# A fused transformer stack: chunks of the cross-attentions' projections prepared ahead of the seams between stages

## The edit

- The parts list of the last half gets new parts: `cx` (ScalarE rounds the context to its high part), `cw` (GpSimd splits the first weights and makes the context's low part, which VectorE made before), and `kp`, `kh`, `kl` 0 to 3 (TensorE, ScalarE and VectorE make the first four chunks).
- The nine ahead chunks get an order of their own, `SEAM`: seven chunks of keys and values, of which four are made between the last RWKV parts and three directly behind them, and then the two of queries behind the norm. For the second attention the seven are made in the last turn of the first one, by `SEAM_CHUNKS`, with its weights loaded and split there too.
- The bias logits are made as 16 rows (one for each head) by 512 columns with the folded key as the fixed operand, get their constant as ScalarE's bias, and are then turned by eight transposes.
- The last turn of the second attention places its value and output products one tile later (`last_turn`). The last MLP's weights are loaded once the last chunk is made.
- The mask row and the row it is multiplied with in the first block become 128 rows, all but the first zero. The arena's buffers are laid out anew, so that the early chunks' buffers don't touch the last RWKV half.

```diff
@@ -113,7 +113,13 @@
             lo, hi = (len(groups) * x // (2 * STEPS) for x in (k, k + 1))
             out.append(((r, h, k), [y for x in groups[lo:hi] for y in x]))
         out.append(((r, h, 2 * STEPS), []))
-    return out + [(None, x) for x in after_steps(1, 1)]
+
+
+    between = {"g2": ["cx", "cw"], "wo": ["kp0", "kp1"], "n2b": ["kh0", "kh1", "kl0", "kl1"], "n2c": ["kp2", "kp3"],
+               "shift0": ["kh2", "kl2", "kh3", "kl3"]}
+    for x in after_steps(1, 1):
+        out += [(None, x)] + [(None, [(n, 1, 1)]) for n in between.get(x[-1][0], ())]
+    return out
 
 
...
@@ -131,6 +137,12 @@
            7: [("k", 3), ("v", 2)]})
 TURN = [[c for n in sorted(x) for c in x[n]] for x in CHUNKS]
 AHEAD = TURN[1]
+
+
+SEAM_CHUNKS = {0: [("k", 0)], 2: [("k", 1)], 3: [("k", 2)], 4: [("v", 0)], 5: [("k", 3)], 6: [("v", 1)], 7: [None, ("v", 2)]}
+SEAM = [c for n in sorted(SEAM_CHUNKS) for c in SEAM_CHUNKS[n] if c] + [c for c in AHEAD if c[0] == "q"]
+N_SEAM = sum(c[0] != "q" for c in SEAM)
+EARLY = 4
 PAIR3 = len(TURN[0]) + len(TURN[1])
 NC3 = H3 // 2 * PAIR3
...
@@ -446,9 +476,10 @@
     N_CTX = CT * B
 
     def turn_chunks(n, p, last):
-
         if last and p:
-            return []
+            at = sum(len([c for c in SEAM_CHUNKS.get(k, ()) if c]) for k in range(n))
+            x = SEAM_CHUNKS.get(n, ())
+            return [None if c is None else (at + len([y for y in x[:k] if y]), c) for k, c in enumerate(x)]
         at = sum(len(CHUNKS[p].get(k, ())) for k in range(n))
         return [(at + k, c) for k, c in enumerate(CHUNKS[p].get(n, ()))]
...
@@ -533,43 +564,46 @@
                 sp.wait_ge(a_bvp, 4)
                 sp.dma_start(CTXT, d["ctxT"]).then_inc(ld_ctx, 16)
 
-                for h in range(2):
-                    sp.wait_ge(r_x[h], 2 * NT)
+                sp.wait_ge(r_x[0], 2 * NT)
...
+                    if a == 0:
+                        load_wp(0, 0)
+                        load_wv(0, 0)
+                        load_wo(0, 0)
...
+                    if a == 0:
+                        sp.wait_ge(a_w, H3)
+                        load_wp(1, 0)
                     sp.wait_ge(a_wo, a * H3 + H3 - 1)
-                    load_wo(H3 - 1)
+                    load_wo(a, H3 - 1)
                     if a == 0:
-
-                        sp.wait_ge(a_w, H3)
-                        sp.wait_ge(a_wo, H3)
                         sp.wait_ge(a_wv, H3 // 2)
-                sp.wait_ge(a_x, 2 * NT)
+                        load_wv(1, 0)
+
+                sp.wait_ge(a_pj, 2 * NC3)
                 sp.dma_start(W1_3, d["w1_3"]).then_inc(ld_mlp[1], 16)
                 sp.dma_start(W2_3, d["w2_3"]).then_inc(ld_mlp[1], 16)
...
@@ -774,7 +808,7 @@
                     pe.wait_ge(a_g, 2 * a + 1)
                     for ct in range(CT):
                         pe.transpose(PS[:, 1, ct * P:(ct + 1) * P], KEY_SUM[:, ct * P:(ct + 1) * P], IDENT)
-                    mm(PS[0:32, 1, E:E + H3], ONES32[:, :], QK[a], start=True, stop=True).then_inc(a_gp, 1)
+                    mm(PS[0:H3, 1, E:E + 32], QK[a], ONES32[:, :], start=True, stop=True).then_inc(a_gp, 1)
 
...
+
+            def early_chunk(k):
+                if k == 0:
+
+                    pe.wait_ge(r_x[0], 2 * NT)
+                    pe.wait_ge(a_w, 1)
+                what, part = SEAM[k]
+                if what == "v":
+                    pe.wait_ge(a_wv, 1)
+                pe.wait_ge(a_cs, 2 * (part + 1) if what == "k" else 2 * B)
+                chunk(k, 0, what, part, 1)
+
             def rwkv_part(name, r, h):
                 H = HALVES[h]
-                if name in ("n1c", "n2c"):
+                if name[:2] == "kp" and stop >= 3:
+                    early_chunk(int(name[2]))
+                elif name in ("n1c", "n2c"):
                     rwkv_norm(r, h, 0 if name == "n1c" else 1)
                 elif name == "z":
                     rwkv_z(r, h)
...
@@ -966,42 +1039,18 @@
                         rwkv_part(*part)
 
             def cross(a):
+                if a == 0:
+                    for k in range(EARLY, N_SEAM):
+                        early_chunk(k)
+
+                    pe.wait_ge(a_lo, N_SEAM)
                 norm_transposes(1 + a, XH3)
                 if a == 0:
-
-                    pe.wait_ge(a_cs, 1)
                     pe.wait_ge(a_bv, 4)
...
 
+                def last_turn(i, p):
+
+                    H = i * 2 + (p + a * H3)
+                    for n in range(NT):
+                        if n + 2 < NT:
+                            scores(n + 2, i, p)
+                        if n == 0:
+                            by_values(B - 1, i, 0, H - 1)
+                        elif n % 2 and n > 1:
+                            by_values((n - 3) // 2, i, p, H)
+                        transposes(n, H)
+                        if n == 1:
+                            out_product(B - 1, H - 1, 0)
+                        elif n % 2 == 0 and n > 2:
+                            out_product((n - 4) // 2, H, p)
+                    out_product(B - 2, H, p)
+                    by_values(B - 1, i, p, H)
+                    out_product(B - 1, H, p)
...
 
 
+
+                for half in range(2):
+                    pe.wait_ge(n_out, 4 * (1 + a) + 2 * half + 2)
+                    for ct in range(CT):
+                        last = mm(PS[0:H3, 5 + half, :], GL[a][:, ct, :], HTF[:, ct, half * HALF:(half + 1) * HALF], start=ct == 0, stop=ct == CT - 1)
+                    last.then_inc(a_ltp, 1)
                 pe.wait_ge(a_w, a * H3 + 1)
                 pe.wait_ge(a_wv, a * (H3 // 2) + 1)
                 pe.wait_ge(a_hs, a + 1)
-                for c, (what, part) in enumerate(AHEAD):
-                    chunk(a * NC3 + c, 0, what, part)
-
+                for c, (what, part) in list(enumerate(SEAM))[N_SEAM:]:
+                    chunk(a * NC3 + c, 0, what, part, 2)
+
+
+                pe.wait_ge(a_lt, 2 * a + 2)
                 for i in range(NT):
-                    for ct in range(CT):
-                        mm(PS[:, 6, i * H3:(i + 1) * H3], HTF[:, ct, i * P:(i + 1) * P], GL[a][:, ct, :], start=ct == 0, stop=False)
...
@@ -1100,6 +1175,9 @@
                     if i % 4 == 3:
                         last.then_inc(a_pbt, 1)
                 pe.wait_ge(a_pbe, 2 * (a + 1))
+                if a == 0:
+
+                    pe.wait_ge(a_lo, NC3 + SEAM.index(("k", 3)) + 1)
                 for i in range(NT):
                     last = mm(PS[:, 2 + i // 2, (i % 2) * E:(i % 2 + 1) * E], PBT[:, i * P:(i + 1) * P], BV[a], start=True, stop=True)
...
 
-                dve.tensor_copy(MASK_ROWS_R, MASK_ROWS)
-                dve.tensor_scalar(MASKB, MASKI, 0.0, NEG, ALU.is_equal, ALU.mult).then_inc(p_mask, 1)
+
+                chain.link(dve.memset(MASK_ROWS_R.bitcast(F32), 0.0))
+                chain.link(dve.memset(MASKB.bitcast(F32), 0.0))
+                chain.wait()
+                dve.tensor_copy(MASK_ROWS_R[0:1], MASK_ROWS)
...
+            def low(count, p, what, part, seam=0):
+                dve.wait_ge(a_hi, count + (N_CTX + 1))
+                bank = PS[:, chunk_bank(what, part, p, seam), :]
+                high, dst = chunk_out(what, part)
+                if what == "v":
+                    ins = dve.tensor_tensor(dst, bank.rearrange("p (k n) -> p k n", k=2), high.bitcast(F32), ALU.subtract)
+                else:
+                    ins = dve.scalar_tensor_tensor(dst, bank, WB[p][:, WHICH[what]:WHICH[what] + 1], high.bitcast(F32),
+                                                   ALU.add, ALU.subtract)
+                ins.then_inc(a_lo, 1)
...
                 if a == 0:
-                    for ct in range(CT):
-                        for k in range(B):
-                            cols = slice(k * TC, (k + 1) * TC)
-                            dve.wait_ge(a_hi, 4 * ct + k + 1)
-                            ins = dve.tensor_tensor(CS3[1][:, ct, cols], CTXT[:, ct, cols], CS3[0][:, ct, cols].bitcast(F32), ALU.subtract)
-                    ins.then_inc(a_cs, 1)
+                    for k in range(EARLY, N_SEAM):
+                        low(k, 0, *SEAM[k], 1)
...
+            def high(count, p, what, part, seam=0):
+                act.wait_ge(a_pj, count + 1)
+                dst = chunk_out(what, part)[0]
+                bank = PS[:, chunk_bank(what, part, p, seam), :]
+                if what == "v":
+                    ins = A(dst, bank.rearrange("p (k n) -> p k n", k=2), ACT.Copy)
+                else:
+                    ins = A(dst, bank, ACT.Identity, bias=WB[p][:, WHICH[what]:WHICH[what] + 1])
+                ins.then_inc(a_hi, 1)
...
+                elif name == "cx" and stop >= 3:
+                    act.wait_ge(ld_ctx, 16)
+
+                    act.wait_ge(r_x[0], 2 * NT)
+                    for k in range(B):
+                        for ct in range(CT):
```

(92 more changed lines are left out.)

280 lines of the change are left out of this document (152 added, 128 removed).

## The computation

```python
def _cross_attention(q_in, kv_in, wq, bq, wk, bk, wv, bv, wo, bo, bias_k, bias_v):
    qh = (q_in @ wq + bq).reshape(b, q_len, H, K)
    kh = (kv_in @ wk + bk).reshape(b, t, H, K)
    vh = (kv_in @ wv + bv).reshape(b, t, H, K)
    kh = jnp.concatenate([kh, jnp.broadcast_to(bias_k, (b, 1, H, K))], axis=1)
    vh = jnp.concatenate([vh, jnp.broadcast_to(bias_v, (b, 1, H, K))], axis=1)
    logits = jnp.einsum('bqhk,bthk->bhqt', qh, kh) / jnp.sqrt(K)
    weights = jax.nn.softmax(logits, axis=-1)
    ctx = jnp.einsum('bhqt,bthk->bqhk', weights, vh).reshape(b, q_len, H * K)
    return ctx @ wo + bo
...
x = _L0_xattn_ref(ctx, x, mask, ...)        # masked attention + MLP
x = _L1_xattn_ref(x, ctx, ...)              # RWKV
x = _L2_xattn_ref(x, ctx, ...)              # RWKV
# _L3: h = LN(x); x = x + cross(h, ctx, weights 1); h = LN(x); x = x + cross(h, ctx, weights 2)
#      x = x + gelu(LN(x) @ w_fc1 + b_fc1) @ w_fc2 + b_fc2
```

## Where the time went without the edit

| | before |
|---|---|
| median of 3 runs | 2037.18 us (2032.7 to 2040.3) |
| the profiled execution's own time | 2034.81 us |
| its span | 2032.8 us |
| TensorE matmul busy | 1836.6 us (90%) |
| VectorE / ScalarE / GpSimd busy | 1398.5 / 947.3 / 530.8 us |
| mean granted TensorE clock | 0.956 |

### One profiled run, no edit

One profiled execution on the slowest core, in us unless ns is written; L12 is line 12 of the kernel. 1 busy time (PEld: TensorE's weight loads), 2 busy tenths in 40 slices (PEclk: granted clock), 3 DMA queues, 4 the chain that ended last, 5 costly groups with the idle time before them and its releaser, 6 DMA issues.

```text
span 2032.8 us, 30885 instructions
## 1 busy us (share of the span) xinstructions
PE 1836.6 (90%) x10128; PEld 1387.4 (68%) x10128; DVE 1398.5 (69%) x3122; ACT 947.3 (47%) x2039; POOL 530.8 (26%) x960
## 2 busy tenths in 40 slices
PE   7898998889887976699999999987999999999979
PEld 4555555633434334589888898875898889888846
DVE  6665772258777793478888787875687888878740
ACT  2544563222323323355555565553455555555531
POOL 3000001002311230143434334322333343434210
PEclk9988999989998997699999999997999999999979
DMA  3000002110200020100000000000000000000010
GB/s 137 14 3 17 1 4 101 54 49 0 83 0 1 0 84 0 32 9 22 21 13 21 8 21 13 10 14 19 9 22 14 21 12 16 21 13 11 1 42 21
DMA packets 18505, 48.40 MB, mean 24 GB/s; under 512 B 2292, under 2 KB 8823, under 8 KB 16631
## 3 DMA queue, kind: packets, MB, share of 16 engines
q1 hardware_dynamic: 18424, 47.34, 7.0%
HBM read 46.22 MB, written 1.05 MB: 23 GB/s over the span
## 4 chain that ended last, share of the span: by engine, by line
PE 51%; DVE 6%; issue 3%; ACT 3%; DVEq 0%; ACTq 0%
PE psum L980 40%; PE psum L1017 5%; PE psum L606 1%; PE psum L614 1%; ACT arena L1720 1%; DVE a_probs_low L1469 1%; DVE small L1418 1%; PE psum L937 1%; PE psum L1081 1%; DVE x_by_token L1443 0%; DVE arena L1152 0%; PE psum L1104 0%; PE psum L593 0%; PE psum L1082 0%; DVE small L1430 0%
## 5 line engine op out<-in xcount | busy, mean ns | idle before, releaser
L1814 POOL TENSOR_TENSOR arena<-arena,small 128x32 f32<-128x32 f32 x256 | 61.3, 239 | 705.3 <-DVE small L1430 705.3
L1720 ACT ACTIVATE arena<-psum,small 128x512 f32<-128x512 f32 x256 | 175.7, 686 | 133.9 <-DVE small L1424 131.4
L980 PE MATMUL psum<-a_probs_high,a_values_high 128*128 128x256 f32 x512 | 146.9, 287 | 36.5 <-issue 21.7
L1469 DVE TENSOR_TENSOR a_probs_low<-psum,a_probs_high 128x512 fp32r<-128x512 f32 x256 | 176.3, 689 | 1.6 <-ACT a_probs_high L1744 1.6
L1418 DVE TENSOR_REDUCE small<-psum 128x1 f32<-128x512 f32 x256 | 174.5, 682 | 3.7 <-PE psum L980 3.7
L1815 POOL TENSOR_SCALAR arena<-arena,small 128x480 f32<-128x480 f32 x256 | 171.0, 668 | 0.0
L1711 ACT ACTIVATE a_keys_high<-psum,arena 128x512 fp32r<-128x512 f32 x128 | 88.1, 688 | 162.5 <-PE psum L980 162.5
L1017 PE MATMUL psum<-selections,arena 128*128 128x128 f32 x1024 | 154.7, 274 | 0.0
L1905 POOL TENSOR_TENSOR arena<-arena 128x512 f32<-128x512 f32 x64 | 80.1, 1253 | 285.7 <-DVE arena L1260 218.5
L1744 ACT ACTIVATE a_probs_high<-psum 128x512 fp32r<-128x512 f32 x256 | 151.7, 593 | 3.0 <-PE psum L1017 1.5
L980 PE MATMUL psum<-a_value_weights_high,ctx_high 128*128 128x256 f32 x512 | 145.3, 284 | 0.4 <-DVE a_queries_low L1399 0.3
(11 more groups left out here) (258 smaller groups left out, 4994.8 us busy)
## 6 DMA issues: line engine op xcount, KB each, us to landing
arena<-in_wp SPq DMA_DIRECT2D x32, 257.0 KB, 2.7
arena<-in_w SPq DMA_DIRECT2D x4, 1024.0 KB, 6.1
ctx_by_channel<-in_wqt SPq DMA_DIRECT2D x2, 2048.0 KB, 11.3
ctx_by_channel<-in_wof SPq DMA_DIRECT2D x2, 2048.0 KB, 8.0
arena<-in_wo SPq DMA_DIRECT2D x32, 128.0 KB, 2.0
arena<-in_wv SPq DMA_DIRECT2D x16, 256.0 KB, 2.8
rwkv_weights<-in_rw SPq DMA_DIRECT2D x1, 3040.0 KB, 9.9
arena<-in_rw SPq DMA_DIRECT2D x1, 3040.0 KB, 9.9
```

The costliest lines, as they stand in the source:

```text
L980: ins = mm(out, x[u], y[v], start=k == 0 and j == 0, stop=k == len(lhsTs) - 1 and j == len(PARTS) - 1)
L1469: dve.tensor_tensor(PT3[n // 2 % 2][1][:, :, cols], PS[:, T_BANKS[n % 2], :].rearrange("p (k n) -> p k n", k=KT3), PT3[n // 2 % 2][0][:, : ...
L1720: A(P3[:, n % 4, :], PS[:, n % 2, :], ACT.Exp, bias=small(1, n, p), scale=SCALE3, accum_out=small(2, n, p)).then_inc(a_exp, 1)
```

## On the chip

The edit saved 2.9% of the run time.

| | before | after |
|---|---|---|
| median | 2036.86 us (4 runs, 2032.7 to 2040.3) | 1977.42 us (4 runs, 1975.69 to 1980.51) |
| ratio of after to before | | 0.9711, 95% interval 0.9689 to 0.9733 |
| the profiled execution's own time | 2034.81 us | 1975.69 us |
| span of the profile | 2032.8 us | 1973.9 us |
| mean granted clock | 0.956 | 0.97 |

The kernel is 59.4 us faster, about twice the 30.5 us that were forecast. The profile's windows, cut at events that both traces have, tell where. In all views PE is TensorE, PEld its weight loads, DVE VectorE, ACT ScalarE and POOL GpSimd. The kernel after, stretch by stretch: length, busy us of TensorE's products and weight loads, VectorE, ScalarE, GpSimd, granted clock, DMA share, GB/s.

A forecast was written before the change was run, and what follows sets the result against it. TensorE was taken to bound the kernel in the recurrent pairs of phases and the heads, but not at the seams. Savings of 15 + 12.5 + 3 = 30.5 us off 2037.2 gave 2006.5 us, in 1996 to 2019.

The forecast's parts named there:

- Queries, bias logits and transposes at the seams: Both seams: 10 us in place of 26.8 at the first, 17 saved; 9 in place of 24.3 at the second, 15 saved.
- The mask product: First block: making the mask product full height, together with the earlier loads, gives about nothing.
- The seven chunks in the last turn: Last turn of the first attention: most of the chunks' 10 us fills TensorE's idle time, and 2.5 us is paid.
- The early work in the recurrent tail: Recurrent tail: GpSimd's context split running beside VectorE costs 3 us, although TensorE is busy only 29.98 of 50 us.
- Three late chunks ahead of the norm, less the context's split: First seam: late chunks, their halves and a table load cost 5 us; VectorE loses 5.84 us of context split.
- The rearranged last turn of the second attention: Last turn of the second attention, with the same idle share of TensorE: rearranging it saves 3 us.
- The strongest way to the other side: Early chunks awaiting GpSimd's split delay the recurrent half 30 us, last turn pays fully: about 2050 us; slower given 0.03.

## Looking back

### Why the prediction was wrong: right stages, terms too small, and one left out

The forecast was 2006.5 us, in 1996 to 2019; measured were 1977.42 us, against 2036.86 before: 59.4 us saved, not 30.5. The direction was right and no stage got much slower; the range was missed on its low side.

The main cause of the measured time is that the two seams (from the last sums of rows to an attention's first scores) give 43.6 us by the traces (46.0 to 21.8 and 34.2 to 14.8 us), since of what stood between the split of the normalised rows and the first scores (nine chunks and 24 small bias products) two query chunks and eight small transposes are left. With the bias logits alone put back by token the seams take 31.7 and 22.2 us: so 26.3 us come from the moved chunks and 17.3 from the bias logits' new form and place. The rest: the mask's height in the first block (8.4 us by its own run), the rearranged last turn, and small differences along the heads.

- **Queries, bias logits and transposes at the seams: the term that missed by most.** The prediction put 10 us for these at the first seam and 9 at the second. From the first query product to the first scores it is 4.8 us at both, where from the first chunk product it had been 26.8 and 24.3: 41.4 us saved by this, not 32. What the step missed is where the head-major bias product stands: ahead of the query chunks, in the 4 us in which TensorE had waited for the rows' low part. Its 4.35 us cost next to nothing there (the queries start 0.4 us after the low part is ready), and they end with TensorE at the higher of its two clock levels (granted clock 1.00): the query products take 0.39 us each, where the first products behind the wait took 0.63 before (0.51). With that product put behind the queries the seams were 5.6 and 5.2 us longer, and with the bias logits by token 9.9 and 7.4 us longer.
- **The mask product was taken to be worth nothing.** That was the step that failed outright. The kernel before with this part alone took 2028.18 us, 8.4 less than before (ratio 0.9957, 0.994 to 0.9973). The 32 products with one row stood among products with 128 rows, and the weight load of each and of its successor did not run beside the product before; from the start of the product ahead to that of the product behind it took 0.75 us at the higher clock with one row, 0.74 with 64 rows and 0.46 with 128. By the starts of the 32 products about 6 of the 9.7 us gained between the first and the last are shorter steps like these, and 3.6 are two stretches at the lower clock level that lasted about 3 us each in place of 10. With 64 rows nothing was gained (ratio 1.0003, 0.9994 to 1.0013). The trace of the kernel before had it, a wait of 0.36 us of the weight load ahead of a mask product, and the prediction did not count it. The Trainium skill, in "TensorE: Matmul & The Clock Gate", Part 3, The mechanism, says that weight loads overlap running products "only when row_grp differs" (row_grp is its name for the strips of 32 rows that an instruction uses); here the loads overlap where both have all 128 rows and wait where the rows differ, and the measurement decides. The same section also names a background weight buffer into which loads can run ahead; the loads of equal height would agree with that.
- **The seven chunks in the last turn** were to cost 2.5 us, since TensorE was busy 29.3 of 40 us there. They cost nothing: 29.9 us from the turn's first transpose to its end before, 29.6 after. That turn goes at 7.3 us for two tiles with and without chunks, so it is not TensorE that sets its pace. That the chain scores, largest, exponential, reciprocal, scaling, transpose does is our reading of the waits; no run changes the chain to test it. Put in one block behind the turn's last tile, the same chunks made the kernel 11.8 us slower (1989.22 us).
- **The early work in the recurrent tail** was to cost 3 us and cost 0.9 (from the last product of the recurrence to the last sums, 40.3 to 41.2 us). The mechanism was right: GpSimd's context split lasts 10.96 us, and a pair of VectorE's operations beside it took 3.31 us in place of 1.41; four others, beside GpSimd's splits of weights that follow, took 2.66 in place of 1.38. What it left out is that the chunks in TensorE's waits keep its clock up: the first eight channel-mix products of that half took 3.70 us, and 6.41 (granted clock 0.57) with the four chunks moved behind the recurrent parts, which made the kernel 9.1 us slower (1986.56 us).
- **Three late chunks ahead of the norm, less the context's split** were reckoned at 5 less 5.84 us; from the last sums of rows to the first product that needs them split it is 17.2 us, not 19.5, so 2.3 saved. Right within 1.5 us.
- **The rearranged last turn of the second attention** was to give 3 us and gave 1.4 (29.7 to 28.3 us). This term was too large; no run has this part alone.
- **The strongest way to the other side**, the recurrent half held up by 30 us behind chunks that wait for the context's split, did not happen: TensorE's longest idle stretch there is the 8.2 us ahead of the output product, 1.9 us more than before. Its "about 2050 us" is not what its terms give: 30 us more and the last turn's other 7.5 us on top of 2006.5 make 2044.

Against the forecast, 9.4 us more came from the seams' products, 8.4 from the mask, 2.8 from the last turn's chunks, 2.1 from the recurrent tail and 1.5 from the stretch ahead of the norm, less 1.6 for the rearranged turn: 22.6 of the 28.9 us. The other 6 lie in stretches that were not rearranged. About 2 of them are in the first block: the profile after has 326.1 us there, and the kernel before with 128 mask rows 328.2, which runs at a granted clock of 0.51 from 41.0 to 44.4 us, where the profile after has 1.00. Why TensorE's clock falls in such a place in one kernel and not in another stays open. So does about half of the 10 us by which the kernel with the bias logits by token was slower than its seams say; 5.7 of them lie in two stretches that begin with 8 to 10 us at a lower granted clock (0.50 to 0.52, against 0.83 and 1.00).

### What to carry to other kernels

Look for the operand that each piece of work truly waits for, and move everything else into waits of a stretch that another chain sets the pace of, in pieces of a tile, not in a block: here about 10 us of products were free in pieces and cost 11.8 us in a block. Work put into the wait right ahead of a burst of products can pay twice, for itself and for the clock that the burst then runs at. A product with one row among products with 128 rows is not a cheap one: try it with the rows of its neighbours, filled with zeros.

### What the runs showed of the hardware

- TensorE's weight load did not run beside the product before it where the two had different numbers of rows (1 or 64 beside 128), and did with 128 beside 128: starts 0.32 and 0.42 us apart in place of 0.23 for products of 512 columns. In the recurrent blocks 64 beside 64 and 32 beside 32 cost no more than 128 beside 128 (0.43 us), a change of rows 0.09 us more. With 128 rows for the 32 mask products the kernel was 8.4 us faster, its shorter stretches at the lower clock level included.
- With GpSimd at operations on tensors in SBUF, 0.6 to 1.37 us each, two groups of VectorE's operations from SBUF took about twice their time (1.41 to 3.31 us, 1.38 to 2.66 us for the same work), while its row statistics and its sums with one operand in PSUM kept their 0.42 us.
- Behind an idle stretch of 5 us TensorE's eight products of 128x512 took 6.41 us, behind one of 0.5 us 3.70 us. During the bias logits made by token, products of 16 columns, it fell to the lower level without an idle stretch: a group went from 0.39 to 0.60 us, the granted clock from 1.00 to 0.59, and the scores behind it began with 8 us at 0.50 to 0.52.
